# A decoder whose engine orders come from a planner: three durations and six priorities of its tables changed

## The chip, the cores and the metric

The kernel runs on one core of one Trainium2 chip. The metric is the time of one execution on the device, in microseconds (us); less is better. The kernel before took 6644.19 us, the median of three runs (6643.26 to 6662.82).

## The reference

A decoder of two layers is applied to 64 independent samples of 128 tokens by 128 channels, with a context of 120 tokens by 128 for each. After each part the input is added and the sum is normalised over the channels:

```
x = layernorm(x + ssd_mixer(x))            # 32 heads, state 64, inner 256, causal conv of 4 taps, SiLU
x = layernorm(x + cross_attention(x, ctx)) # 16 heads of 8, key mask
x = layernorm(x + moe(x))                  # 8 experts of 256, top 2 gates (all experts are computed)
x = layernorm(x + self_attention(x))       # 16 heads, causal mask after the softmax
x = layernorm(x + decoder_block(x, ctx))   # diagonal self part, cross attention of 8 heads, ReLU FFN of 512
x = layernorm(x + cells(x))                # 6 attention nodes in a row, 8 heads each
```

The mixer projects 128 channels to 4352 + 256 + 32, runs a convolution over time with SiLU on the 4352, forms decays from cumulative sums, and multiplies for every head C B^T, the decays and x. All is float32.

## The kernel before, in words

**Items.** The work of one sample is a chain of small items, written out by `chain()`: `conv` (17 jobs of up to four 128-channel tiles: TensorE projects into a bank of PSUM, ScalarE takes the last tap out at L1189, VectorE adds three taps at L1557), `conv_silu` (ScalarE's tanh at L1200, GpSimd's two products at L1388 and L1389), `dt`, `z` and `cum`, four `ssd` steps, then the attentions. An attention is `qkv` (three projections; ScalarE takes out one masked copy of the queries for each head of a group of heads at L1253, the keys at L1260 and the values at L1261; in the 16-head cross attention, CROSS0, VectorE takes keys and values), `scores` (TensorE, then VectorE's maxima at L1637 into `top_score`), `turn_m` (transpose of the maxima, L1035), `probs` (TensorE again, ScalarE's exp at L1276 or L1278), in the causal self attention SELF1 also `causal_p` (four products with the causal mask on GpSimd, L1379), `pv`, `turn_v` (transpose at L1076, division at L1643 and L1644), `turn_o` (L1081) and `project`. The experts are `experts_up` (four jobs; ScalarE L1294 and L1300, GpSimd L1388 and L1389, VectorE L1671) and `experts_down` (TensorE: a bias product and 32 matmuls with `down_w`; VectorE: the sum over the experts, L1679, L1692, L1694 and L1703, then the statistics, L1503 and L1504). TensorE's instructions all go through one helper, so that most of them have line L834.

**Bodies.** Five samples (slots) are in flight, each at another place of the chain: `SPLIT` says at which item a slot's sample passes from one trip to the next. A trip holds for each slot the rest of its old sample's chain and the first part of its new one's. There are four bodies: FILL (new parts alone), STEADY (a loop of eleven trips, counted by hardware), LAST (five old, four new) and DRAIN (four old). At the end of a body every engine drains and waits for the others, SyncE clears the semaphores and starts them again.

**The planner.** The order of the items on each engine, and the PSUM bank of each, is fixed before the kernel is built, by `schedule()`, a list scheduler in Python. It knows each item's parts: `engine_times(kind, what)` gives (engine, wait, duration) triples, where the wait counts from the start of the part before; `bank_use` says when a bank is free again; `HOP` is the time of a signal. The planner takes, over and over, the part with the earliest possible start, and of several with the same start the one with the longest path still ahead plus `URGENCY` of its kind:

```python
choices.append((at, -path[s][k] - URGENCY.get(items[k][0], 0), s, k, engine))
...
at, _, s, k, engine = min(choices)
```

Paths and urgencies are in the planner's microseconds. A kind with a higher urgency goes sooner. The result, `turns`, is a list for each engine; the engines run their lists in order, and semaphores, not the planned times, say when an instruction may start. SyncE's stores and loads inside a trip are put in the order of the planned ends of `norm x6`, `add_x5` and `qkv` of the second cross attention. On TensorE the items of one slot stay in the order of its chain. At most two silus are between tanh and GpSimd's end (two buffers `tanh_v`), in one common order with `experts_up`.

Of the kernel before, what the change touches and what calls it, by code (L numbers as in the profile page):

```python
# [188 lines left out]
def engine_times(kind, what):  # L189


    residual = ("dve", 0.49, 0.83), ("pool", 0.5, 0.85)
    wide = what is CROSS0 or what is SELF1
    if kind == "qkv":
        return {0: (("pe", 0, 0.65), ("dve", 0.88, 0.54), ("act", 0.6, 1.3)),
                1: (("pe", 0, 0.65), ("act", 0.88, 1.8))}.get(what.n, (("pe", 0, 0.65), ("act", 0.88, 1.2)))
    if kind == "scores":
        return {0: (("pe", 0, 1.7), ("dve", 2.09, 2.35)), 1: (("pe", 0, 0.8), ("dve", 1.16, 2.48))}.get(
            what.n, (("pe", 0, 0.42), ("dve", 0.71, 1.37)))
    if kind == "probs":  # L200
        return {0: (("pe", 0, 1.65), ("act", 2.05, 2.42)), 1: (("pe", 0, 1.65), ("act", 2.05, 2.06))}.get(
            what.n, (("pe", 0, 0.85), ("act", 1.17, 1.21)))
    if kind == "pv":
        return {0: (("pe", 0, 0.8), ("act", 1.13, 0.6)), 1: (("pe", 0, 1.6), ("act", 2.0, 0.6))}.get(
            what.n, (("pe", 0, 0.38), ("act", 0.7, 0.38)))
    if kind == "turn_v":
        if what is SELF1:
            return ("pe", 0, 0.42), ("dve", 0.64, 1.45), ("pool", 1.55, 0.85)
        return (("pe", 0, 0.42), ("dve", 0.64, 0.56)) if wide else (("pe", 0, 0.2), ("dve", 0.42, 0.52))
    if kind == "project":  # L210
        return (("pe", 0, 0.42), ("act", 0.65, 0.36)) if what.cell is not None else (("pe", 0, 0.15), *residual)
    if kind == "causal_p":
        return ("pool", 0, 1.27), ("pool", 1.27, 1.27), ("pool", 1.27, 1.27), ("pool", 1.27, 1.27)
    if kind == "norm":
        return ("dve", 0, 0.34),
    if kind == "turn_x":
        return (("pe", 0, 0.1), ("act", 0.31, 0.46 if what in AFFINE else 0.27)) + (
            (("~pool", 0.04, 0.46 * len(BACKGROUND[what])),) if what in BACKGROUND else ())
    if kind == "conv":
        return ((("pe", 0, 0.43), ("act", 0.75, 0.81), ("dve", 0.85, 1.62)) if what == 0 else  # L220
                (("pe", 0, 0.87), ("act", 1.1, 1.5), ("dve", 1.6, 1.62), ("dve", 1.62, 1.62)))
    if kind == "conv_silu":
        return (("act", 0, 0.41), ("pool", 0.49, 1.53)) if what == 0 else (("act", 0, 0.63), ("pool", 0.65, 2.62))
    return {
        "dt": (("pe", 0, 0.5), ("act", 1.0, 2.0), ("dve", 2.1, 0.25)),
        "z": (("act", 0, 1.1), ("pool", 1.14, 1.53)),
        "cum": (("pe", 0, 0.2), ("dve", 0.5, 1.3)),
        "turn_xs": (("pe", 0, 0.2), ("act", 0.45, 0.37)),
        "ssd": (("pe", 0, 2.38), ("act", 0.9, 1.2), ("dve", 1.72, 1.28)),
        "ssd_out": (("pe", 0, 0.43),),  # L230
        "gated": (("dve", 0, 1.2),),
        "mixer_out": (("pe", 0, 0.35), ("dve", 0.75, 0.83), ("pool", 0.92, 0.86)),
        "turn_m": (("pe", 0, 0.1), ("act", 0.31, 0.27)),
        "turn_o": (("pe", 0, 0.1), ("act", 0.31, 0.27)),
        "turn_comb": (("pe", 0, 0.1), ("act", 0.31, 0.27)),
        "mask": (("pool", 0, 1.17),),
        "gate": (("pe", 0, 0.1), ("dve", 0.4, 0.64), ("pool", 0.7, 0.36)),
        "gates": (("act", 0, 0.21), ("pool", 0.25, 2.36)),
        "experts_up": (("pe", 0, 1.75), ("act", 1.09, 1.8), ("pool", 1.9, 2.62), ("dve", 2.75, 1.12)),
        "experts_down": (("pe", 0, 4.0), ("dve", 1.2, 4.8), ("pool", 4.9, 0.86)),  # L240
        "own_out": (("pe", 0, 0.15), *residual),
        "lin1": (("pe", 0, 0.87), ("act", 1.2, 1.13)),
        "lin2": (("pe", 0, 0.87), ("dve", 1.24, 1.22), ("pool", 0.92, 1.0)),
        "add_x4": (("dve", 0, 0.9), ("pool", 0.98, 0.85)),
        "turn_node": (("pe", 0, 0.1), ("dve", 0.47, 0.87), ("pool", 0.6, 0.87)),
        "add_x5": (("dve", 0, 0.9), ("pool", 0.98, 0.85)),
    }[kind]
# [50 lines left out]
PE_ITEM = 0.08  # L298
CONV_AHEAD = 2

URGENCY = dict(ssd_out=-40, causal_p=40, turn_x=40, conv=-20, lin1=-40, pv=5, conv_silu=-10, experts_down=-40)

# [13 lines left out]
def schedule(sequences):  # L318

    parts = [[tuple((e, w, t + (PE_ITEM if e == "pe" else 0.0)) for e, w, t in engine_times(kind, what))
              for kind, what, _ in items] for items in sequences]
    banks_of = [[len(list(psum_jobs(kind, what, 0))) for kind, what, _ in items] for items in sequences]
# [65 lines left out]
    while True:  # L390
        choices = []
        for s, items in enumerate(sequences):
            waiting = [k for k in range(len(items)) if end[s][k] is None][:14]
            for k in waiting:
                at = ready(s, k)
                if at is not None:
                    engine = parts[s][k][len(began[s][k])][0].strip("~")
                    choices.append((at, -path[s][k] - URGENCY.get(items[k][0], 0), s, k, engine))
        if not choices:
# [1429 lines left out]
```

How the kernel before makes its waits and increments, by code:

```python
            def wait_once(eng, signal, n):  # L705
                if reached.get(signal.num, 0) < n:
                    eng.wait_ge(signal, n)
                    reached[signal.num] = n
# [24 lines left out]
        def end_trip(eng, name):  # L734
            eng.drain().then_inc(engines_done, 1)
            eng.wait_ge(go[name], 1)
            eng.nop().then_inc(go[name], -1)
# [29 lines left out]
            def end_body(body):  # L768
                for s in slots:
                    if s in body.newer:
                        sync.wait_ge(x_loaded[s], 16)
                        sync.wait_ge(ctx_loaded[s], 48)
                        sync.wait_ge(res_loaded[s], 16)
                    if s in body.older:
                        sync.wait_ge(stored[s], 16)
                sync.wait_ge(engines_done, 4)
                sync.sem_clear(trip_sems)
                for name in go:
                    sync.sem_inc(go[name], 1)
# [1 line left out]
            def steady(body, i):  # L782
# [10 lines left out]
                        events.append((body.end["qkv", CROSS1, s], "context", s))  # L793
                    events.append((body.end["add_x5", None, s], "residual", s))
                for _, name, s in sorted(events):
                    if name == "context":
                        b, n = body.turn["qkv", CROSS1.n, s]
                        sync.wait_ge(bank_full[b], n)
                        load_ctx(i + 1, s)
                    elif name == "residual":
                        sync.wait_ge(y_stats[s], body.stats_count(s, "x6"))
                        load_residual(i + 1, s)
```

## Time and profile before

| | |
|---|---|
| median of three runs | 6644.19 us |
| the profiled execution's own time | 6656.81 us |
| its span, first to last instruction | 6654.7 us |
| mean granted TensorE clock | 0.944 |
| busy: TensorE / its weight loads | 5819.8 / 4732.7 us |
| busy: VectorE / ScalarE / GpSimd | 4637.8 / 4371.0 / 3383.4 us |
| TensorE matmuls in the trace | 73187 |

The span is what lies between the first and the last instruction; 2.1 us of the execution lie around it. Busy times of an engine are the union of its instructions; TensorE's matmuls overlap each other and their weight loads. The granted clock is a share of 2.4 GHz: 1.00 is that level, 0.5 would be 1.2 GHz, and a value between is a mixture over the stretch. "<-" in brackets behind an idle time names what ended it.

### The profile page before, as it was taken

The page shows a single profiled execution, that of the slowest core. Times are in us where ns is not written, and L with a number is a line of the kernel's source. Part 1 is how long each engine was busy: PE and PEld are TensorE (multiplying, and loading weights), DVE is VectorE, ACT ScalarE, POOL GpSimd, SP SyncE. Part 2 cuts the span into 40 slices and gives each one's busy share as a digit, 9 for nine tenths or more (in the row PEclk, how much of TensorE's full clock was granted, in tenths as well). Part 3 has the DMA queues.
Part 4 walks back from the last instruction along what each step waited for, and adds up shares of the span by engine and source line. Part 5 has one row for each costly group of instructions (what it writes and reads, how often), then busy time and mean ns, then how long its engine had stood idle before and what let it go on. Part 6 is the DMA issues. An engine that isn't in the chain of part 4 may idle for free. (4 is left out here: it accounts for less than half of the span.)

```text
span 6654.7 us, 185893 instructions
## 1 busy us (share of the span) xinstructions
PE 5819.8 (87%) x73187; PEld 4732.7 (71%) x73187; DVE 4637.8 (70%) x15516; ACT 4371.0 (66%) x12737; POOL 3383.4 (51%) x4553
## 2 busy tenths in 40 slices
PE   5888889888888889889888888898898898898887
PEld 4767777777677677677777777777777777777775
DVE  5856866866866866866866866876776776776753
ACT  4656756757756756766766766766766766766754
POOL 3643653654654553554554554564564564464541
PEclk8989999999999999999999999999999999999998
DMA  2000000000000000000000000000000000000000
GB/s 87 2 6 3 4 7 3 4 7 3 4 6 4 4 6 4 4 6 4 4 6 4 4 3 7 4 3 7 4 3 7 4 3 7 4 3 6 4 2 3
DMA packets 57260, 43.36 MB, mean 7 GB/s; under 512 B 30328, under 2 KB 55296, under 8 KB 55680
## 3 DMA queue, kind: packets, MB, share of 16 engines
q1 hardware_dynamic: 56320, 30.76, 1.6%
q8 instruction: 597, 9.78, 0.6%
q14 instruction: 343, 2.81, 0.1%
HBM read 26.55 MB, written 4.19 MB: 5 GB/s over the span
## 5 line engine op out<-in xcount | busy, mean ns | idle before, releaser
L834 PE MATMUL bank<-big 32*128 32x128 f32 (+7 forms) x20006 | 1524.8, 343 | 313.8 <-DVE top_score L1637 93.0
L1557 DVE SCALAR_TENSOR_TENSOR big<-bank,cols,big 128x127 f32<-128x127 f32 (+2 forms) x6144 | 1630.6, 343 | 132.4 <-ACT big L1189 131.2
L834 PEld LDWEIGHTS bank<-big 32*128 32x128 f32 (+3 forms) x20006 | 1003.7, 193 | 619.3 <-issue 285.8
L1388 POOL TENSOR_TENSOR tanh_v<-tanh_v,big 128x512 f32<-128x512 f32 x768 | 976.0, 1271 | 842.8 <-ACT tanh_v L1200 664.0
L1637 DVE TENSOR_REDUCE top_score<-bank 128x2 f32<-128x256 f32 (+3 forms) x2304 | 936.7, 470 | 474.6 <-PE bank L834 473.4
L1389 POOL TENSOR_TENSOR big<-tanh_v,big 128x512 f32<-128x512 f32 x768 | 978.4, 1274 | 60.2
L1189 ACT ACTIVATE big<-bank,cols 128x128 f32<-128x128 f32 x2048 | 767.0, 466 | 284.0 <-PE bank L834 282.8
L1278 ACT ACTIVATE big<-bank 128x256 f32<-128x256 f32 (+2 forms) x2048 | 676.5, 423 | 380.0 <-PE bank L834 379.9
L1347 POOL TENSOR_SCALAR rstd<-mv 128x1 f32<-128x1 f32 x640 | 145.3, 227 | 1456.0 <-DVE mv L1504 1320.1
L834 PE MATMUL bank<-x_in_T,in_w 128*128 128x128 f32 x4608 | 680.7, 293 | 47.2 <-DVE big L1557 14.6
L834 PE MATMUL bank<-big,shape_c 32*128 32x128 f32 (+2 forms) x13312 | 673.0, 284 | 15.2 <-ACT head_values L1261 11.9
L834 PEld LDWEIGHTS bank<-x_in_T,in_w 128*128 128x128 f32 x4608 | 605.2, 204 | 91.7 <-issue 20.6
L834 PEld LDWEIGHTS bank<-big,shape_c 32*128 32x128 f32 (+2 forms) x13312 | 616.2, 176 | 72.2 <-issue 35.7
L834 PE MATMUL bank<-big,cell_w 128*128 128x128 f32 x3072 | 525.3, 296 | 52.1 <-ACT big L1242 34.5
L834 PE MATMUL bank<-big,up_w 128*128 128x128 f32 x4096 | 508.2, 278 | 6.8 <-DVE top_score L1637 4.2
L834 PEld LDWEIGHTS bank<-big,cell_w 128*128 128x128 f32 x3072 | 426.0, 200 | 106.4 <-ACT big L1242 46.0
L834 PEld LDWEIGHTS bank<-big,up_w 128*128 128x128 f32 x4096 | 477.0, 192 | 25.5 <-DVE top_score L1637 9.5
L1585 DVE TENSOR_TENSOR ring_l<-bank,ring_l 128x512 f32<-128x512 f32 x512 | 329.7, 687 | 210.8 <-PE bank L834 208.2
L834 PE MATMUL bank<-big,head_values 128*17 128x128 f32 (+3 forms) x11264 | 440.5, 281 | 9.9 <-DVE top_score L1637 6.9
L1282 ACT ACTIVATE big<-bank 128x256 f32<-128x256 f32 (+1 forms) x576 | 249.1, 437 | 227.6 <-PE bank L834 225.0
L1349 POOL TENSOR_TENSOR rstd<-rstd,minus_half 128x1 f32<-128x1 f32 x640 | 361.2, 564 | 53.3
L1253 ACT ACTIVATE big<-bank,cell_bias,shape_c 128x128 f32<-128x128 f32 x768 | 313.9, 469 | 97.0 <-PE bank L834 96.9
(176 smaller groups left out, 10525.5 us busy)
## 6 DMA issues: line engine op xcount, KB each, us to landing
x_in_T<-in_x_T SPq DMA_DIRECT2D x64, 64.0 KB, 2.9
big<-in_prep SPq DMA_DIRECT2D x1, 4096.0 KB
x_N<-in_x SPq DMA_DIRECT2D x64, 64.0 KB, 1.8
out_x<-y SPq DMA_DIRECT2D x64, 64.0 KB, 1.6
ctx_T<-in_ctx_T SPq DMA_DIRECT2D x64, 60.0 KB, 1.8
in_w<-in_w_in SPq DMA_DIRECT2D x1, 2320.0 KB
up_w<-in_up SPq DMA_DIRECT2D x1, 2048.0 KB
misc_w<-in_misc SPq DMA_DIRECT2D x1, 1412.0 KB
```

The source lines that it names most:

```text
L834: return pe.matmul(o, lhsT, rhs, start=start, stop=stop, skip_group_check=True)
L1189: ins = act.activation(v[:, t, :], b[:, t * P:(t + 1) * P], ACT.Identity, scale=col("taps", TAPS * ch + TAPS - 1), bias=col("conv_b", ch))
L1253: ins = act.activation(queries_T(s, a)[:, m, :], b[:, 0:TOK], ACT.Identity, bias=bias, scale=const(f"heads{a.heads}")[:, m:m + 1])
L1278: ins = act.activation(to, sc, ACT.Exp, scale=what.scale)
L1282: read_out(act.activation(mixed_T(s, what), b[:, 0:what.rounds * TOK].rearrange("p (r t) -> p r t", r=what.rounds), ACT.Copy), (kind, what ...
L1347: link(pool.tensor_scalar(rstd[:, s, 0:1], mv[:, s, 1:2], 1e-6 if name == "node" else 1e-5, None, ALU.add))
L1349: pool.tensor_tensor(rstd[:, s, 1:2], rstd[:, s, 0:1], minus_half[:], ALU.pow).then_inc(rstd_ready[s], 1)
L1388: link(pool.tensor_tensor(th, th, u, ALU.mult))
L1389: pool.tensor_tensor(u, th, u, ALU.add).then_inc(silu_done, 1)
L1557: ins = dve.scalar_tensor_tensor(out=v[:, t, back:], in0=b[:, t * P:(t + 1) * P - back], scalar=col("taps", TAPS * ch + TAPS - 1 - back), ...
L1585: read_out(dve.tensor_tensor(m, b[:], m, ALU.mult), ("bc", t, s, odd))
L1637: read_out(dve.tensor_reduce(tops(s, a, j), b, AX, ALU.max), job)
```

## The change

Three entries of the planner's table of durations get other numbers, and the table of urgencies gets other values for four of its kinds and two new ones, six in all. All else, every instruction included, stays as it is; only the order in which each engine runs its items, the bank that an item gets and the order of SyncE's transfers can come out differently.

```diff
     if kind == "qkv":
-        return {0: (("pe", 0, 0.65), ("dve", 0.88, 0.54), ("act", 0.6, 1.3)),
-                1: (("pe", 0, 0.65), ("act", 0.88, 1.8))}.get(what.n, (("pe", 0, 0.65), ("act", 0.88, 1.2)))
+        return {0: (("pe", 0, 0.65), ("dve", 0.88, 0.54), ("act", 0.65, 1.5)),
+                1: (("pe", 0, 0.65), ("act", 0.88, 1.46))}.get(what.n, (("pe", 0, 0.65), ("act", 0.88, 1.2)))
...
-        "experts_down": (("pe", 0, 4.0), ("dve", 1.2, 4.8), ("pool", 4.9, 0.86)),
+        "experts_down": (("pe", 0, 4.0), ("dve", 1.9, 4.0), ("pool", 4.1, 0.86)),
...
-URGENCY = dict(ssd_out=-40, causal_p=40, turn_x=40, conv=-20, lin1=-40, pv=5, conv_silu=-10, experts_down=-40)
+URGENCY = dict(ssd_out=-40, causal_p=-10, turn_x=40, conv=-20, lin1=20, pv=5, conv_silu=-40, experts_down=-5, scores=10, z=20)
```

In the first entry, 0 is the 16-head cross attention and 1 the causal self attention.

## Rows read from the trace of the kernel before

**Rows 1.** The page: busy time of each engine, and forty slices of the span.

```profile
PE 5819.8 (87%) x73187; PEld 4732.7 (71%) x73187; DVE 4637.8 (70%) x15516; ACT 4371.0 (66%) x12737; POOL 3383.4 (51%) x4553
...
PE   5888889888888889889888888898898898898887
```

**Rows 2.** Windows by body: length, busy of each engine, clock, DMA share, GB/s.

```profile
0.00:67.00 67.00, 22.94 (x99) 20.66 (x100) 16.32 (x92) 1.28 (x1) 4.25 (x9) 1.00 0.54 213
67.00:439.50 372.50, 299.29 (x3275) 236.57 (x3275) 262.95 (x893) 224.35 (x587) 211.44 (x257) 0.85 0.01 1
2968.80:3481.30 512.50, 455.10 (x5710) 371.40 (x5710) 361.50 (x1205) 341.57 (x995) 264.10 (x355) 0.94 0.02 5
6013.60:6485.70 472.10, 420.15 (x5329) 341.53 (x5329) 317.08 (x1072) 310.18 (x922) 237.53 (x327) 0.96 0.02 4
6485.70:6654.70 169.00, 130.72 (x1677) 99.09 (x1677) 62.47 (x204) 83.36 (x282) 25.90 (x55) 0.85 0.01 3
```

**Rows 3.** Timeline: first load of a body on SyncE's queue, TensorE at a seam.

```profile
439.51 0.35 SPq L754 DMA_DIRECT2D x_in_T<-in_x_T  x1
...
2972.18 0.80 PE L834 MATMUL bank<-misc_w,big 128*128 128x128 f32 x2 [4.92 <-issue]
...
6013.64 0.34 SPq L754 DMA_DIRECT2D x_in_T<-in_x_T  x1
```

**Rows 4.** TensorE's waits from 2968.8 to 3481.3 us: total, times, longest.

```profile
PE bank L834 <- DVE top_score L1637: 10.0, 11, 2.9
PE bank L1081 <- DVE big L1644: 3.7, 6, 1.0
...
PE bank L1035 <- DVE top_score L1637: 2.0, 4, 0.8
```

**Rows 5.** Timeline: the three items whose durations are changed; start, duration.

```profile
3110.30 1.50 ACT L1253 ACTIVATE big<-bank,cols,shape_c 128x128 f32<-128x128 f32 x4
...
2974.30 1.14 ACT L1253 ACTIVATE big<-bank,shape_c 128x128 f32<-128x128 f32 x4 [6.63 <-PE bank L834]
...
2975.47 0.30 ACT L1261 ACTIVATE head_values<-bank 128x128 f32<-128x128 f32 x1
...
3001.51 0.48 PE L834 MATMUL bank<-expert_b,big 8*128 8x128 f32 x2
...
3003.84 0.28 DVE L1679 TENSOR_TENSOR y<-bank,x_N 128x128 f32<-128x128 f32 x1
...
3007.69 0.18 DVE L1504 BATCH_NORM_AGGREGATE mv<-stats 128x2 f32<-128x6 f32 x1
```

**Rows 6.** Timeline from 3168 to 3176 us, around a down projection.

```profile
3168.64 3.84 PE L834 MATMUL bank<-down_w,big 128*128 128x128 f32 x32
3169.69 0.29 DVE L1679 TENSOR_TENSOR y<-bank,x_N 128x128 f32<-128x128 f32 x1
...
3175.07 1.41 DVE L1637 TENSOR_REDUCE top_score<-bank 128x2 f32<-128x256 f32 x4
...
3176.07 0.73 PE L834 MATMUL bank<-big 32*128 32x128 f32 x16 [2.94 <-DVE top_score L1637]
```

**Rows 7.** Silus: a causal block, GpSimd's waits in the trip, groups, the first body.

```profile
3205.80 4.95 POOL L1379 TENSOR_TENSOR big<-big,shape_c 128x512 f32<-128x512 f32 x4
...
POOL tanh_v L1388 <- ACT tanh_v L1200: 71.0, 22, 10.3
...
L1389 POOL TENSOR_TENSOR big<-tanh_v,big 128x512 f32<-128x512 f32 x768 | 978.4, 1274 | 60.2
...
PE bank L834 <- POOL big L1389: 4.5, 1, 4.5
```

**Rows 8.** One window (columns as in rows 2), and a matmul block at two times.

```profile
3030.30:3050.80 20.50, 17.02 (x229) 14.56 (x229) 15.70 (x59) 13.10 (x39) 10.95 (x13) 0.82 0.01 1
...
3178.64 1.42 PE L834 MATMUL bank<-big,shape_c 32*128 32x128 f32 x16
3185.77 0.62 PE L834 MATMUL bank<-big,shape_c 32*128 32x128 f32 x16
```

## The prediction

> **What bounds the kernel now.** First the busy shares and the forty slices of the page [rows 1]: TensorE is busy 87% of the span and at eight tenths or more in every slice but the first and the last, while VectorE stands at 70%, ScalarE at 66% and GpSimd at 51%. The reader is to see that one engine is near its limit, evenly over the run, and that no other is. Then the windows [rows 2], which give the budget: 67.0 us of loading and preparation, 372.5 us for the first body (only new samples), one repeated trip of 512.5 us, 472.1 us for the last full body and 169.0 us for the drain. The transfers of x that open a trip [rows 3] begin at 439.51 us and, for the body after the eleven trips, at 6013.64 us, so a trip takes (6013.64 - 439.51) / 11 = 506.7 us on average. The sum 67.0 + 372.5 + 11 x 506.7 + 472.1 + 169.0 is the span of 6654.7 us.
>
> Third, what TensorE is idle for. In the trip shown it is busy 455.1 of 512.5 us [rows 2], so 57.4 us are gaps. Some 4.9 us of that is the seam between trips [rows 3], where every engine drains; no order inside a trip changes it. The waits of TensorE in that trip [rows 4] name the rest: 10.0 us in 11 pieces for VectorE's maxima over scores (L1637) and 2.0 us more in front of the turning of those maxima (L1035), then many smaller sums such as 3.7 us in 6 pieces for the divided attention (L1644). No releaser dominates. So 52 us a trip, some 10%, is all that an order could win, and it lies in many small places.
>
> **The change part by part.** No instruction is added or removed, no semaphore, no DMA is issued elsewhere by hand. What changes is the input of the planner that runs before the kernel is built, so a duration in the table costs nothing on the chip by itself: it counts only where it turns the order of two items on an engine.
>
> *Do the three corrections fit?* The trace says yes for all three [rows 5]. The four query evictions of the 16-head cross attention take 1.50 us; the table had 1.3, now 1.5. In the causal attention the four query evictions start at 2974.30 and the value eviction ends at 2975.47 + 0.30 = 2975.77: 1.47 us; the table had 1.8, now 1.46. VectorE's part of the experts' down projection runs from 3003.84 to 3007.69 + 0.18 = 3007.87, 4.03 us, when it starts 2.33 us behind TensorE's first product at 3001.51; the table had 4.8 starting at 1.2, now 4.0 starting at 1.9. The planned end of VectorE moves only from 6.0 to 5.9 us, but 0.7 us in front of it are now open for another VectorE item, and GpSimd's variance work is planned 0.1 us sooner. Five samples pass each of these places in a trip. The corrected planned occupancies are 5 x 0.8 = 4.0 us of VectorE, 5 x 0.34 = 1.7 us less of ScalarE and 5 x 0.2 = 1.0 us more. VectorE and ScalarE are busy 361.5 and 341.6 of 512.5 us [rows 2], so none of this is capacity that TensorE waits for; its worth is in what is better placed.
>
> *What a bad placement costs.* One is in view [rows 6]: VectorE begins the down projection's sums at 3169.69, is held by them (4.03 us in the other instance [rows 5]) and by what is queued behind, and gets to the maxima of another sample's scores only at 3175.07. TensorE ends its 3.84 us of down products at 3172.48, does one more block, and then stands still for 2.94 us, until 3176.07. The old priority (-40 for experts_down) did not stop that placement; the new one is -5, and scores rise from 0 to +10, on VectorE as well as on TensorE. Here scores first would close the gap. Bounds of this term: below, nothing gained; above, all 12.0 us of TensorE's waits on the maxima in the trip. I take the size of the one gap that shows the mechanism, 2.9 us a trip, since the other waits on maxima are mostly the plain latency of an attention.
>
> *The other priorities.* A priority acts only in a tie: the planner takes the earliest possible start first, and the longest remaining path plus the priority only among items that could start at the same time; for a busy engine these are all that are queued. conv_silu falls from -10 to -40, causal_p from +40 to -10, z rises to +20, lin1 from -40 to +20. The first two reorder GpSimd: a silu of four tiles holds it for 2 x 1.27 us, and the four causal products hold it together for 4.95 us [rows 7]. GpSimd is half idle, and TensorE waited for its silu once in the run, 4.5 us in the first body [rows 7]. z and lin1 come sooner where they tie. I count these at nothing, hidden by TensorE's queue of projection matmuls; with that cover gone a late silu costs its own length, below. SyncE's stores and loads follow the planned ends too, but each is issued in 0.33 to 0.4 us and the DMA engines are busy 2% of a trip [rows 2, 3]: nothing.
>
> *The clock.* TensorE's granted clock is 0.94 over the trip [rows 2] and 0.82 in a slice where TensorE was busy 17.02 of 20.5 us [rows 8]; between 1.2 and 2.4 GHz that is a third of the slice at the lower level. A block of sixteen 32x128 matmuls took 1.42 us just behind the 2.94 us gap and 0.62 us seven us later [rows 8]. So closing a gap of 3 us can give back up to 0.8 us more. I add nothing for it, as other gaps may open.
>
> The page "TensorE: Matmul & The Clock Gate" of the Trainium skill, section "Part 1: The HAM clock gate", says that an idle TensorE falls to half clock and sustained work raises it again. By that rule a steady order would gain twice, the gap and the slow work behind it, and a ragged one lose twice; with 0.8 on each 2.9 us the sum below would be 44 us in place of 35. The trace agrees in direction [rows 8].
>
> *Sum.* 2.9 us for each of eleven trips and the last full body, 12 x 2.9 = 35 us. Loading, the first body and the drain: 0. The drain holds only the last parts of four samples, TensorE is busy 130.72 of its 169.0 us and at a clock of 0.85 [rows 2], so it is mostly the latency of one chain, which a priority among samples does not shorten; the first body could move, but no row shows me which way. The profiled execution took 6656.8 us; 6656.8 - 35 = 6622. It stands 12.6 us above the median of 6644.2, so on the median's scale I predict 6609 us, 0.5% faster.
>
> **The rivals.**
> *A, no effect.* The 52 us are many latencies of 1 to 3 us; a new order closes some gaps and opens as many, or, where starts rarely tie, the orders come out nearly alike and the change does not do what it says. For it: the waits are scattered [rows 4], the table's ends moved by 0.1 us. Against it: six priorities move by 10 to 60 us and queues are long. Time 6644, within 0.3% either way (20 us, about what a measurement of this kernel can tell from no change).
>
> *B, slower: the down projection in front.* With -5 for -40, its 0.48 + 3.84 us block of TensorE [rows 5, 6] is taken ahead of another sample's short attention products more often, and VectorE is held for 4 us right behind it. Then gaps such as that at 3173 become more, not fewer. Each further one a trip costs 12 x 2.9 = 35 us: 6644 + 35 = 6679 with one. It decides as soon as TensorE's waits on L1637 in a trip exceed today's 12.0 us by what other places save. For it: the measured gap followed exactly such a block. Against it: scores rise too.
>
> *C, slower: late silus.* GpSimd waits 71.0 us a trip for ScalarE's tanh, up to 10.3 us at once [rows 7], so the pair of tanh buffers is fed late already. Demoted by 30 us, a last silu of a sample (2.54 us) can end behind TensorE's readiness for the scan. One uncovered a trip is 12 x 2.5 = 30 us: 6674. For it: that wait of 4.5 us. Against it: it happened only in the first body.
>
> *D, much faster.* The orders improve all along: half of the 12.0 us on maxima and 3 us in the evictions, 9 us a trip, 12 x 9 = 108 us: 6536.
>
> **How the numbers follow.** The forecast, 20 to 75 us faster, gets 0.38; D and the space towards it 0.10; A 0.19; B 0.18; C 0.15. None is dominant, since a list schedule answers small changes of its input with moves all over, and what the trace shows is one gap that the change aims at against several that it could open. Faster 0.48, same 0.19, slower 0.33. The range leaves out the outer part of D and of B and C: from 6560 us (84 below, 7 a trip) to 6690 us (46 above, somewhat more than one uncovered silu or gap a trip). The forecast's own range is 6569 to 6624.
>
> **What would show it.** Right: trips near 503.5 us between transfers of x; the same 5710 TensorE rows a trip, busy about as long or a little less; waits of TensorE on L1637 and L1035 under 12.0 us; a granted clock at or above 0.944; a drain of 169 us and a first body near 372 us. Wrong by A: trips of 505 to 508 us. By B: longer waits on L1637 or on L1694, and blocks of down_w followed by gaps. By C: TensorE waiting for L1389 in the trips. What makes it wrong most easily is that TensorE's gaps move to places no row here names, or that the first body or the drain, which I set at nothing, changes by tens of us.

## The result, and the profile after

The changed kernel takes 6581.6 us (median of four runs, 6578.0 to 6590.2) against 6650.6 us of the kernel before, measured in turn (median of four runs, one more than the three stated ahead): ratio 0.9896, 95% interval 0.9876 to 0.9917, 1.04% faster. The forecast was 6609 us, 0.5% faster. The changed kernel's profiled execution took 6584.6 us, of which the span is 6582.5 us; the spans differ by 72.2 us.

The page of the changed kernel, span and busy time of each engine (compare [rows 1]):

```profile
span 6582.5 us, 185980 instructions
PE 5798.6 (88%) x73187; PEld 4701.5 (71%) x73187; DVE 4568.2 (69%) x15516; ACT 4383.7 (67%) x12737; POOL 3394.6 (52%) x4553
```

The same instructions are there, and TensorE is busy 21.2 us less in all. The windows of the changed kernel by body, then those of all eleven trips together, first of the kernel before and then of the changed one (columns as in [rows 2]):

```profile
67.00:429.50 362.50, 293.56 (x3275) 237.75 (x3275) 264.74 (x893) 223.79 (x587) 211.65 (x257) 0.86 0.01 2
2935.50:3433.80 498.30, 445.63 (x5710) 361.36 (x5710) 354.78 (x1205) 342.07 (x995) 264.97 (x355) 0.95 0.02 5
5942.40:6413.00 470.60, 417.88 (x5331) 343.46 (x5332) 320.81 (x1072) 311.38 (x922) 238.24 (x327) 0.94 0.02 4
6413.00:6582.50 169.50, 130.75 (x1676) 99.25 (x1674) 62.45 (x204) 83.74 (x282) 25.99 (x55) 0.85 0.01 3
```

```profile
439.50:6013.60 5574.10, 4946.70 (x62810) 4034.83 (x62810) 3978.99 (x13255) 3751.88 (x10945) 2904.26 (x3905) 0.95 0.02 5
```

```profile
429.50:5942.40 5512.90, 4933.40 (x62811) 4000.27 (x62810) 3903.92 (x13255) 3763.48 (x10945) 2914.49 (x3905) 0.94 0.02 5
```

The first load of x of a trip and of the last full body, in the changed kernel's timeline:

```profile
429.47 0.35 SPq L754 DMA_DIRECT2D x_in_T<-in_x_T  x1
...
5942.37 0.34 SPq L754 DMA_DIRECT2D x_in_T<-in_x_T  x1
```

A trip now takes (5942.37 - 429.47) / 11 = 501.2 us, 5.6 less than before [rows 3]. The difference of the spans is made of 10.0 us in the first body (362.5 for 372.5), 61.2 us in the eleven trips and 1.0 us in the last two bodies. In the trips, TensorE is busy 13.3 us less, and idle 579.5 us in place of 627.4, 47.9 less.

TensorE's waits in all eleven trips (total, times, longest), first in the kernel before, then in the changed one (for one trip of before see [rows 4]). "issue" stands for the seams between the bodies:

```profile
PE bank L834 <- DVE top_score L1637: 110.3, 119, 2.9
PE bank L834 <- issue: 49.7, 10, 5.4
...
PE bank L834 <- ACT head_values L1261: 24.7, 55, 1.1
...
PE bank L1035 <- DVE top_score L1637: 18.9, 44, 0.8
...
PE bank L834 <- ACT big L1278: 16.6, 32, 1.0
...
PE bank L834 <- DVE big L1671: 12.8, 11, 1.2
...
PE bank L990 <- DVE top_score L1637: 2.5, 11, 0.2
```

```profile
PE bank L834 <- ACT head_values L1261: 73.3, 82, 1.7
...
PE bank L834 <- issue: 47.4, 10, 5.1
PE bank L834 <- ACT big L1278: 46.7, 89, 0.8
PE bank L834 <- DVE big L1671: 40.0, 33, 2.5
...
PE bank L834 <- DVE top_score L1637: 38.0, 66, 1.1
...
PE bank L1035 <- DVE top_score L1637: 11.5, 25, 0.6
```

The waits for the maxima fell from 110.3 + 18.9 = 129.2 to 38.0 + 11.5 = 49.5 us, 79.7 less, more than all idle time that the trips lost. Elsewhere waits rose: behind the value eviction (L1261) by 48.6 us, the exponentials (L1278) by 30.1, the experts' products (L1671) by 27.2. So the named wait went, and a good part of it came back under other names. Which of the many moved items made the trips shorter, the rows do not say; nor do they say why TensorE was busy 13.3 us less while its clock was a little lower.

### The profile page after: what moved, and what is told of

The parts are those of the page before. It is cut to its first block and busy times, and to the rows that moved or that the text cites. A ratio compares the mean times of both kernels' runs of the same rounds, so it can differ in the third digit from the quotient of the medians.

```text
span 6582.5 us, 185980 instructions
## 1 busy us (share of the span) xinstructions
PE 5798.6 (88%) x73187; PEld 4701.5 (71%) x73187; DVE 4568.2 (69%) x15516; ACT 4383.7 (67%) x12737; POOL 3394.6 (52%) x4553
## 5 line engine op out<-in xcount | busy, mean ns | idle before, releaser
L834 PE MATMUL bank<-big 32*128 32x128 f32 (+6 forms) x20006 | 1510.5, 346 | 308.1 <-ACT head_values L1261 62.0
L1557 DVE SCALAR_TENSOR_TENSOR big<-bank,cols,big 128x127 f32<-128x127 f32 (+2 forms) x6144 | 1629.5, 336 | 68.1 <-ACT big L1189 66.9
L834 PEld LDWEIGHTS bank<-big 32*128 32x128 f32 (+3 forms) x20006 | 988.2, 196 | 610.6 <-issue 248.4
L1637 DVE TENSOR_REDUCE top_score<-bank 128x2 f32<-128x256 f32 (+3 forms) x2304 | 936.8, 468 | 429.6 <-PE bank L834 426.5
L1278 ACT ACTIVATE big<-bank 128x256 f32<-128x256 f32 (+2 forms) x2048 | 676.2, 421 | 292.9 <-PE bank L834 290.8
L834 PE MATMUL bank<-x_in_T,in_w 128*128 128x128 f32 x4608 | 672.5, 290 | 24.5 <-DVE big L1557 11.8
L834 PE MATMUL bank<-big,shape_c 32*128 32x128 f32 (+2 forms) x13312 | 645.7, 284 | 2.6 <-DVE top_score L1637 2.6
L834 PEld LDWEIGHTS bank<-x_in_T,in_w 128*128 128x128 f32 x4608 | 599.0, 202 | 63.7 <-issue 22.5
L834 PEld LDWEIGHTS bank<-big,shape_c 32*128 32x128 f32 (+2 forms) x13312 | 593.4, 176 | 59.8 <-issue 31.6
L834 PE MATMUL bank<-big,cell_w 128*128 128x128 f32 x3072 | 534.8, 298 | 62.8 <-ACT big L1287 39.4
L834 PEld LDWEIGHTS bank<-big,cell_w 128*128 128x128 f32 x3072 | 426.4, 200 | 131.6 <-ACT big L1287 47.5
L834 PE MATMUL bank<-big,up_w 128*128 128x128 f32 x4096 | 505.0, 279 | 17.3 <-DVE top_score L1637 10.8
L834 PEld LDWEIGHTS bank<-big,up_w 128*128 128x128 f32 x4096 | 475.0, 192 | 35.8 <-DVE top_score L1637 13.1
L834 PE MATMUL bank<-big,head_values 128*17 128x128 f32 (+3 forms) x11264 | 459.7, 288 | 5.1 <-ACT big L1278 3.7
L1671 DVE SCALAR_TENSOR_TENSOR big<-bank,cols,big 128x128 f32<-128x128 f32 x1024 | 287.1, 342 | 214.2 <-POOL big L1389 211.8
```

The lines of the kernel that those rows point to most:

```text
L834: return pe.matmul(o, lhsT, rhs, start=start, stop=stop, skip_group_check=True)
L1278: ins = act.activation(to, sc, ACT.Exp, scale=what.scale)
L1557: ins = dve.scalar_tensor_tensor(out=v[:, t, back:], in0=b[:, t * P:(t + 1) * P - back], scalar=col("taps", TAPS * ch + TAPS - 1 - back), ...
L1637: read_out(dve.tensor_reduce(tops(s, a, j), b, AX, ALU.max), job)
L1671: ins = dve.scalar_tensor_tensor(out=ht, in0=b[:, t * P:(t + 1) * P], scalar=col("e2", 4 * what + t), in1=ht, op0=ALU.add, op1=ALU.mult)
```

## The experiments

Two theories. **P (parts):** each corrected duration and each priority acts at a place of its own, above all scores and experts_down at the maxima, and the parts add up. **W (whole):** a list schedule answers any change of its input with moves all over; durations and priorities are good only in the combination that was chosen, and the chip follows, roughly, the end that the planner itself works out for its order. That end is arithmetic on the table of durations, no measurement: first body + 11 x trip + last full body + drain. It is 359.4 + 11 x 474.2 + 452.5 + 155.0, 6182.8 with the unrounded parts, for the kernel before, and 6114.4 for the changed one: 68 us less, where the chip showed 69. Part by part the agreement is looser: for first body, trips and last full body the planned gains are 13.0, 48 and 7.5 us (346.4, 469.8 and 445.0 planned for the changed kernel), the measured ones 10.0, 61.2 and 1.5. It is also one case; the experiments ask whether it holds. The kernel before was timed again beside each group of runs and took 6650.3 to 6652.2 us, so that kernels of different groups can be compared.

**Durations alone.** The three new durations in the kernel before.

```diff
 # kernel before, with
-"experts_down": ... ("dve", 1.2, 4.8), ("pool", 4.9, 0.86)
+"experts_down": ... ("dve", 1.9, 4.0), ("pool", 4.1, 0.86)
 # and both qkv durations as changed; URGENCY as before
```

> The kernel before with the three corrected durations alone, all priorities as they were. Theory P (parts: each correction removes bad placements of its own and the parts add up): between no change and a third of the gain, 6625 to 6650 us against 6650.6 of before. Theory W (whole: the durations and priorities are only good together, because a list schedule reorders everywhere on any change of its input, and the chip follows the end that the planner works out for its own order): the planner's own end, first body + 11 trips + last body + drain, is 6182.8 for the kernel before, 6114.4 for the changed one and 6326.7 here, so 144 us more: 6795 us, clearly slower.

Measured: 6851.9 us, ratio 1.0302 (1.0285 to 1.0320). Three numbers meant to fit the trace better cost 3%. P fails; W has the sign, and is 57 us short of the measured time.

**Priorities alone.** The new URGENCY in the kernel before, old durations.

```diff
 # kernel before, durations kept
-URGENCY = dict(ssd_out=-40, causal_p=40, ...)
+URGENCY = dict(ssd_out=-40, causal_p=-10, turn_x=40, conv=-20, lin1=20, pv=5, conv_silu=-40, experts_down=-5, scores=10, z=20)
```

> The kernel before with the six changed priorities alone, all durations as they were. Theory P: most of the gain, since the priorities aim at the waits for the maxima: 6580 to 6620 us. Theory W: the planner's own end is 6273.3, 90.5 more than before: 6741 us, slower than before.

Measured: 6742.2 us, ratio 1.0138 (1.0109 to 1.0168). P fails again; W's 6741 us is met. Neither half is faster than the kernel before, both together are. The parts do not add up: +201, +92, and together -69 us.

**The prediction's own step.** Only experts_down and scores.

```diff
 # kernel before, with the experts_down duration as changed and
-URGENCY = dict(..., conv_silu=-10, experts_down=-40)
+URGENCY = dict(..., conv_silu=-10, experts_down=-5, scores=10)
```

> The kernel before with only what the prediction's step names: the corrected duration of experts_down, its priority -5 and scores +10. Theory P: TensorE's waits for the maxima (L1637) fall as in the changed kernel, from 10 to about 3.5 us a trip, and the time to 6590 to 6620 us. Theory W: the planner's own end is 6264.2, 81.4 more than before: 6732 us, with the waits moved elsewhere.

Measured: 6757.6 us, ratio 1.0166 (1.0149 to 1.0182). TensorE's waits in this kernel's eleven trips:

```profile
PE bank L834 <- DVE big L1557: 55.7, 55, 1.9
...
PE bank L834 <- DVE big L1671: 52.2, 22, 4.1
PE bank L834 <- ACT big L1287: 46.6, 45, 1.8
...
PE bank L990 <- DVE x_N L1508: 41.6, 22, 3.1
...
PE bank L990 <- DVE top_score L1637: 24.9, 22, 1.8
PE bank L834 <- DVE top_score L1637: 23.0, 76, 0.6
PE bank L1035 <- DVE top_score L1637: 22.0, 22, 1.6
...
PE bank L1081 <- DVE top_score L1637: 8.4, 11, 0.8
```

and the windows of its trips:

```profile
428.80:6081.20 5652.40, 4989.20 (x62810) 4060.81 (x62810) 3975.05 (x13255) 3761.72 (x10945) 2905.55 (x3905) 0.93 0.02 5
```

This is the run that decides about the mechanism. The wait that the step aimed at fell as it said, from 110.3 to 23.0 us. Part of it only moved to other instructions of TensorE: over all four lines that wait for the maxima (L834, L1035, L990, L1081) it fell from 131.7 to 78.3 us. And the trips took 5652.4 us, 78.3 longer than before: 35.8 us more idle time, under the names of conv taps (L1557), experts (L1671), the turned outputs of the attentions (L1287) and norms (L1508), and 42.5 us more busy time. P fails; W's 6732 us is 26 us short. Closing the most visible wait is not the same as shortening the trip.

**One priority taken back at a time.** Scores at 0, in the changed kernel:

```diff
-URGENCY = dict(..., experts_down=-5, scores=10, z=20)
+URGENCY = dict(..., experts_down=-5, z=20)
```

> The changed kernel with the priority of scores back at 0, all else as changed. Theory P: the gain at the maxima is lost, some 80 us in eleven trips at most: 6600 to 6660 us. Theory W: the planner's own end is 6376.3, 261.9 more than for the changed kernel: 6843 us, much slower than either.

Measured: 6786.6 us, ratio to before 1.0204 (1.0187 to 1.0221), 205 us above the changed kernel. The waits for the maxima cannot carry that: at 60.7 + 39.9 + 5.5 = 106.1 us in the trips (L834, L1035, L1081), they are 56.6 us above those of the changed kernel, and the trips are 197.4 us longer (5710.3 for 5512.9). W's 6843 us has the sign and is 56 us too long.

conv_silu at -10:

```diff
-URGENCY = dict(..., conv_silu=-40, experts_down=-5, scores=10, z=20)
+URGENCY = dict(..., conv_silu=-10, experts_down=-5, scores=10, z=20)
```

> The changed kernel with conv_silu back at -10, all else as changed. Rival C of the prediction (demoted silus cost time) expects this to be faster than the changed kernel, by up to 30 us. Theory W: the planner's own end is 6318.4, 204 more: 6786 us, much slower.

Measured: 6686.4 us, ratio to before 1.0060 (1.0045 to 1.0075). Taking the demotion back costs 105 us: the reverse of rival C. W had the sign, with twice the size.

causal_p at +40:

```diff
-URGENCY = dict(ssd_out=-40, causal_p=-10, turn_x=40, ...)
+URGENCY = dict(ssd_out=-40, causal_p=40, turn_x=40, ...)
```

> The changed kernel with causal_p back at +40, all else as changed. Theory P: GpSimd's order matters little, within 10 us of 6582. Theory W: the planner's own end is 6119.9, 5.5 more: 6587 us, with the same scatter of tens of us around it.

Measured: 6578.4 us, ratio to before 0.9891 (0.9876 to 0.9906): no difference from the changed kernel that these runs could tell.

**One duration taken back.** The cross attention's evictions with the value that the trace contradicts [rows 5]:

```diff
-return {0: (("pe", 0, 0.65), ("dve", 0.88, 0.54), ("act", 0.65, 1.5)),
+return {0: (("pe", 0, 0.65), ("dve", 0.88, 0.54), ("act", 0.6, 1.3)),
```

> The changed kernel with the old duration of the 16-head cross attention's evictions (wait 0.6, 1.3 us), all else as changed. Theory P: the correction is worth 5 x 0.2 us a trip at most, up to 11 us: 6582 to 6593 us. Theory W: the planner's own end is 6123.8, 9.4 more than 6114.4 of the changed kernel: 6591 us if the chip follows even so small a difference; the orders differ in many places, so a scatter of its own, tens of us by the misses of the first four runs (6 to 57 us), can cover it.

Measured: 6521.2 us, ratio to before 0.9810 (0.9796 to 0.9824), 60 us faster than the changed kernel. The less true number gave the better kernel, and against the planned ends. Is the old value good by itself, or was that a draw?

**Searched priorities.** To see whether a lower planned end is worth anything where it is close to the best, priorities were drawn at random and kept when the planner's end fell. The first run takes the best of eight searches, the second the next best.

```diff
 # changed kernel, with
+URGENCY = dict(ssd_out=-60, turn_x=10, conv=-20, lin1=10, pv=5, conv_silu=-70, scores=10, qkv=-10, cum=5, norm=10, turn_v=50, causal_p=-20, z=30)
```

> The changed kernel's durations, and priorities found by a random search for the least end that the planner works out for its own order (best of eight searches). Theory W: the planner's own end is 6027.4, 87 less than for the changed kernel. The nine kernels measured so far lie 368 to 525 us above their planned end, 451 on average: 6478 us, between 6395 and 6552. Theory P, by which only better placements at the maxima count, has nothing to say for such a gain: 6560 to 6600 us.

Measured: 6555.6 us, ratio to before 0.9854 (0.9838 to 0.9869).

```diff
 # changed kernel, with
+URGENCY = dict(ssd_out=-20, causal_p=-10, turn_x=60, conv=-30, lin1=-5, conv_silu=-70, scores=10, ssd=-20, experts_down=60, gates=-5, z=30, norm=-5)
```

> As the run before, from the second best of the eight searches, an unlike set of priorities. The planner's own end is 6055.9. Theory W: 6507 us, between 6424 and 6581.

Measured: 6553.4 us, ratio 0.9853 (0.9838 to 0.9868). Both beat the changed kernel, by 26 and 28 us, less than the 87 and 59 us that the planned ends promised. The first lies between the two forecasts, 4 us above W's range and 4 below P's; the second lies in W's.

The same with the old three durations:

```diff
 # kernel before, durations kept, with
+URGENCY = dict(ssd_out=-40, causal_p=75, turn_x=60, conv=-30, lin1=-40, pv=5, conv_silu=-25, experts_down=-30, z=-5)
```

> The old three durations, and the priorities of the best of four searches of the same length under them. The planner's own end is 6159.0, 24 less than for the kernel before. Theory W: 6610 us, between 6527 and 6684. If corrected durations matter for themselves, the distance to the planned end should be larger here than in the two runs ahead.

Measured: 6562.3 us, ratio 0.9867 (0.9852 to 0.9882). So with none of the corrections, a new set of priorities gives as much as the change gave and some more. The distance to the planned end is smaller here (403 us) than in the two runs ahead (528 and 497), not larger. The corrections are not needed for the gain. Whether they help a search at all is open: its results are 7 and 9 us apart, and it had four searches against eight.

**The cross attention's value twice more.** The first searched set with 0.6, 1.3:

> Priorities of the first searched run, with the old duration of the 16-head cross attention (0.6, 1.3). The planner's own end is 6000.5. Theory W: 6451 us, between 6369 and 6526. If the old value is better for the chip by itself, as it was in the changed kernel (60 us), this is faster than the first searched run by about as much.

Measured: 6513.5 us, ratio 0.9799 (0.9786 to 0.9813), 42 us faster than its partner and the fastest kernel of the study. The second searched set with 0.6, 1.3:

> Third pair on the duration of the 16-head cross attention's evictions: the second searched set of priorities, with the old value (0.6, 1.3). Twice the kernel with the old value was faster (by 60 and 42 us). If the old value is better for the chip by itself, this is 40 to 60 us faster than the second searched run's 6553: 6493 to 6513 us. If those were draws of the order, the planner's own end decides, 6100.3 against 6055.9, 44 more: 6570 to 6600 us, with a scatter of 50 us.

Measured: 6609.1 us, ratio 0.9941 (0.9928 to 0.9955), 56 us slower than its partner. Two pairs gained and one lost, and in two of the three the planned end had the sign: the old value has no merit of its own that these runs show.

**All fourteen kernels**, medians against planned ends, and TensorE's mean granted clock in the profiled execution:

| kernel | planned end | measured | measured - planned | clock |
|---|---|---|---|---|
| before | 6182.8 | 6650.6 | 468 | 0.944 |
| changed | 6114.4 | 6581.6 | 467 | 0.935 |
| durations alone | 6326.7 | 6851.9 | 525 | 0.925 |
| priorities alone | 6273.3 | 6742.2 | 469 | 0.931 |
| experts_down and scores | 6264.2 | 6757.6 | 493 | 0.926 |
| scores back | 6376.3 | 6786.6 | 410 | 0.934 |
| cross attention back | 6123.8 | 6521.2 | 397 | 0.947 |
| causal_p back | 6119.9 | 6578.4 | 459 | 0.942 |
| conv_silu back | 6318.4 | 6686.4 | 368 | 0.943 |
| searched, first | 6027.4 | 6555.6 | 528 | 0.934 |
| searched, second | 6055.9 | 6553.4 | 497 | 0.949 |
| searched, old durations | 6159.0 | 6562.3 | 403 | 0.954 |
| first, cross attention back | 6000.5 | 6513.5 | 513 | 0.947 |
| second, cross attention back | 6100.3 | 6609.1 | 509 | 0.936 |

Of the 91 pairs, the planned end puts 75 in the measured order. Of the 61 pairs whose planned ends lie over 80 us apart it is right in 60; of the 30 closer ones in 15, no better than a coin. The bound of 80 us was chosen after the fact, and the pairs share their fourteen kernels, so the counts describe these kernels and promise nothing as exact for others. A straight line through the fourteen points has slope 0.82, correlation 0.90 and a scatter of 49 us. What the line leaves over goes with the granted clock (correlation -0.70): kernels above the line had the lower clocks. Planned end and clock together leave a scatter of 30 us, with 49 us for 0.01 of clock. That is a relation over fourteen kernels, in which the clock was not set apart.

The executions of one and the same kernel say more, since there the order is held fixed. The kernel with the new priorities alone took 6728.7 us at a clock of 0.937 and 6764.9 us at 0.928. Over the 36 executions of the kernel before that stand beside the experiments, 6639.6 to 6673.4 us, time falls by 46 us for 0.01 more of clock (correlation -0.91); over all 93 executions, each taken against the mean of its kernel, by 42 us (correlation -0.93). So much of what one kernel scatters, and as it seems part of what the planned ends miss, goes with the clock. No run set the clock by itself, so that it is the cause stays unproven.

## Why the prediction was right, and where its reasons were not

- *Budget and bound:* right. Most of the gain in the trips, 47.9 of 61.2 us, lies in TensorE's idle time, and none in anything that another engine's capacity sets; the seam and the drain stayed (4.54 us for 4.92 at a seam, 169.5 us for 169.0).
- *The corrections fit the trace:* right for the two evictions, doubtful for the down projection. There the duration fits the instance of [rows 5], the start does not: 2.33 us behind TensorE's first product against 1.9 planned, so that VectorE ends at 6.36 us, farther from the new 5.9 than from the old 6.0. In the other instance [rows 6] TensorE starts with the bias product and VectorE's part ends with L1504:

```profile
3168.23 0.48 PE L834 MATMUL bank<-expert_b,big 8*128 8x128 f32 x2
...
3174.80 0.18 DVE L1504 BATCH_NORM_AGGREGATE mv<-stats 128x2 f32<-128x6 f32 x1
```

From 3169.69 to 3174.98 that is 5.29 us, starting 1.46 us behind, nearer the old entry (4.8 starting at 1.2) than the new one. The duration is a matter of the order around it as well. The corrections were put at "what is better placed"; alone they cost 201 us, and the search without them reached 6562.3 us.
- *The sum, 2.9 us a trip at the maxima:* right in sign, mis-sized on both sides. The maxima (L834 and L1035) gave 79.7 / 11 = 7.2 us a trip, other waits took 32 of the 80 us back (idle time fell 47.9 us), and busy time fell by 13.3 us. Net 5.6 us a trip for the 2.9 of the sum. The last full body gave 1.5 us of its 2.9.
- *The first body at nothing:* wrong by 10.0 us. No row was at hand, and that was said; the planned first body fell from 359.4 to 346.4 us.
- *"Here scores first would close the gap":* the failed step as a reason for the time. The wait fell when that was done alone, and the kernel lost 1.7%. No part tried alone carries the gain; as far as these runs show, it belongs to the order as a whole. The forecast came out in sign and range, but not for the reason that it gave: that was luck.
- *The other priorities at nothing:* wrong for conv_silu, which alone is worth 105 us in the changed kernel; right there for causal_p, 3 us. z and lin1 were tried in no run by themselves. The priority of scores, which the sum did count, is worth 205 us in the changed kernel, six times the whole sum of 35 us.
- *Rival A* (a reshuffle with no net effect) had its mechanism half right: gaps close and others open. It is the size of the draw that it missed, from -137 to +201 us over the variants. *Rival B* did not come about: waits at L1637 fell. VectorE's own waits for the down products (L1694) did grow in the changed kernel, from 63.8 to 142.4 us in the trips, at no cost that shows. *Rival C* was refuted in the changed kernel. *D* was the direction of what a search can reach: 6513.5 us for the 6536 guessed.
- *The clock:* predicted at or above 0.944, measured 0.935, by the mean clocks and spans some 855 us at the lower level in place of some 745 (estimates). So no part of the gain can be put to a higher clock. The price of a gap, up to 0.8 us for the slow work behind it, was also too small. It came from one block of matmuls [rows 8], which starts 2.6 us behind the end of the gap, not just behind it, and is only a part of what ran slowly. Windows of the kernel before, around that gap (3173.1 to 3176.1):

```profile
3173.10:3176.00 2.90, 0.03 (x4) 0.00 (x0) 2.73 (x10) 2.03 (x7) 2.74 (x4) 1.00 0.00 0
3176.00:3178.00 2.00, 1.68 (x22) 1.21 (x24) 1.97 (x6) 0.81 (x3) 1.88 (x3) 0.89 0.00 0
3178.00:3180.00 2.00, 2.00 (x25) 1.78 (x24) 2.00 (x8) 0.26 (x1) 0.00 (x0) 0.50 0.00 0
3180.00:3184.00 4.00, 4.00 (x32) 3.24 (x30) 2.51 (x10) 2.60 (x11) 0.00 (x0) 0.50 0.02 4
3184.00:3186.00 2.00, 2.00 (x29) 1.86 (x29) 0.12 (x1) 1.60 (x4) 0.94 (x1) 0.90 0.00 0
```

The clock is 1.00 through the gap, falls to 0.50, the 1.2 GHz level, when TensorE is at work again, and comes back while TensorE is busy without a pause. By the mixed stretches some 6.8 us passed at the lower level; up to half of that, 3.4 us, is lost where the work goes by the clock (estimates). The changed kernel shows the same around another down projection. First TensorE's timeline, then four windows:

```profile
3294.89 0.69 PE L834 MATMUL bank<-big 32*120 32x512 f32 x1 [2.54 <-DVE big L1671]
...
3298.79 0.38 PE L1106 MATMUL bank<-shape_c,comb 128*8 128x128 f32 x1 [1.84 <-ACT big L1276]
3300.62 1.24 PE L834 MATMUL bank<-big 32*128 32x128 f32 x16 [1.45 <-ACT big L1276]
...
3304.34 6.68 PE L834 MATMUL bank<-down_w,big 128*128 128x128 f32 x32
```

```profile
3290.00:3296.50 6.50, 3.83 (x46) 2.61 (x47) 3.90 (x17) 5.09 (x15) 3.53 (x3) 1.00 0.00 0
3296.50:3297.00 0.50, 0.45 (x7) 0.18 (x2) 0.50 (x4) 0.24 (x1) 0.00 (x0) 0.68 0.00 0
3297.00:3300.60 3.60, 0.38 (x1) 0.10 (x2) 2.61 (x11) 3.59 (x7) 0.00 (x0) 0.50 0.01 2
3300.60:3311.00 10.40, 10.38 (x84) 9.19 (x85) 4.28 (x15) 3.23 (x8) 8.96 (x8) 0.53 0.01 2
```

Here the wait of 2.54 us ends at 3294.89, the clock is still 1.00 until 3296.5, with TensorE at work, and falls to 0.50 just before the next wait begins (3298.79 - 1.84 = 3296.95). So the waits of 1.84 and 1.45 us stand behind the fall and did not bring it about. The clock stays low through nearly ten microseconds of full work: the 32 products take 6.68 us where they took 3.84 at the full clock [rows 6], 2.8 us lost in this block alone. The planner's table has one duration for them, 4.0 us, and knows nothing of the clock.

The rule cited in the prediction, from the Trainium skill, "TensorE: Matmul & The Clock Gate", section "Part 1: The HAM clock gate", is that idleness lowers the clock and work raises it. The two places above agree in kind, with the fall behind a gap of 2.94 and of 2.54 us and the rise in the midst of unbroken work. The doubled gain that the prediction worked out by it did not come, since the mean clock fell.

## What to carry to other kernels

When a planner or list scheduler sets the order, treat a change of its inputs as a new draw of the whole order: do not argue it from one gap, and do not test its parts alone, since each part can lose where the whole wins. The planner's own end was a usable filter here for differences above some 80 us (1.2%) and useless below; so generate several candidates near its best and time them on the chip, which gave 6513.5 us, 1.0% below the changed kernel. Do not expect a truer duration to pay by itself: the corrected ones lost alone, and the three orders found by search under one or the other came out within 9 us of each other. And read a duration from more than one instance, since the order around it changes it.

## What the runs showed of the hardware

The granted clock differs by kernel, 0.925 to 0.954, with the same instructions in another order, and by execution of one kernel, 0.928 to 0.937 for the priorities alone; the slower executions had the lower clocks. Around a gap of TensorE of 2.94 us in the kernel before and one of 2.54 us in the changed kernel, the clock was 1.00 through the gap, fell to 0.50 with TensorE at work again, and stayed there for some 6.8 and some 13.7 us (estimates from the mixed stretches), most of it full work; a block of 32 products took 6.68 us in it for 3.84. So in these two places a gap went with a loss behind it as well as its own length. What a short wait costs in general, no run shows.
